# Layer 0 graph attention: 16 barriered steps of four units become one block of 64 units

### What is the reference?

```python
# x: (32, 256, 128) float32, adj: (256, 256) of zeros and ones, W: (128, 384), four heads of 32
def _L0_gnn_ref(h, W, adj):
    ...
    qkv = h @ W
    ...
    q, k, v = (qkv[0], qkv[1], qkv[2])
    mask = jnp.where(adj == 0, -jnp.inf, 0.0)
    scores = jnp.einsum('bhid,bhjd->bhij', q, k) / np.sqrt(HEAD_DIM) + mask
    attn = jax.nn.softmax(scores, axis=-1)
    out = jnp.einsum('bhij,bhjd->bhid', attn, v)
    return out.transpose(0, 2, 1, 3).reshape(Bn, Nn, OUT_DIM)
...
x = x + _L0_gnn_ref(_layernorm(x, axis=-1), L0_gnn_W, adj)
# seven more blocks of the same form (layernorm, block, add) follow
```

### What was edited?

The loop over steps and its barriers go; the 64 units run in one unrolled block with one set of counting semaphores. The scores of a unit are issued two units ahead, the product with v one unit behind the transposes. The projections of a later step are issued a piece per unit (key, value, turn of the normalized rows, query), through one PSUM bank. The tiles of q, k, v, the turned probabilities and the outputs get two buffers. The second half of the turned probabilities is now copied by VectorE in place of ScalarE. The scores still have one set of four PSUM banks. The order on TensorE and VectorE, cut to the core:

```diff
-        def body(i, s, other):
-            with nc.Block() as block:
...
-                    scores(0)
-                    for u in range(UNITS):
-                        if u + 1 < UNITS:
-                            scores(u + 1)
-                        pe.wait_ge(s["probs_ready"], H * (u + 1))
...
-                        if u == 1:
-                            ln_tensor(core, pe, s, VB)
...
-                        nc.scalar.activation(pT[:, 4:8, :].rearrange("p a b -> p (a b)"), PS[:, 1, :], ACT.Copy)\
-                            .then_inc(s["pT_right"], 1)
...
-        first_norm(core, sets[1])
-        steps(core, sets, STEPS, body)
...
+                def scores(u):
+                    n, t = u // G4, u % G4
+                    pe.wait_ge(s["lead_read"], 4 * n + 3)
+                    if u:
+                        pe.wait_ge(s["masked"], u)
...
+                def turned(u):
+                    pe.wait_ge(s["probs"], H * (u + 1))
+                    if u:
+                        pe.wait_ge(s["pT_left"], u)
+                        pe.wait_ge(s["pT_right"], u)
...
+                def attended(u):
+                    n, t = u // G4, u % G4
+                    pe.wait_ge(s["lead_read"], 4 * (n + 1))
+                    if u >= 2:
+                        pe.wait_ge(s["normed"], u - 1)
+                    for half in (1, 0):
+                        pe.wait_ge(s["pT_right" if half else "pT_left"], u + 1)
...
+                for u in range(UNITS):
+                    n, t = u // G4, u % G4
+                    if u:
+                        attended(u - 1)
+                    turned(u)
+                    if t == 0 and n + 1 < STEPS:
+                        key(n + 1)
+                    if t == 1 and n + 1 < STEPS:
+                        value(n + 1)
+                    if u + 2 < UNITS:
+                        scores(u + 2)
+                    if t == 2 and n + 2 < STEPS:
+                        turn(n + 2)
+                    if t == 3 and n + 2 < STEPS:
+                        query(n + 2)
+                attended(UNITS - 1)
...
+                for u in range(UNITS):
+                    n, t = u // G4, u % G4
+                    if u + 1 < UNITS:
+                        exponentials(u + 1)
+                    left(u)
...
+                def right(u):
+                    dve.wait_ge(s["pT_psum"], u + 1)
+                    nc.vector.tensor_copy(pT[:, u % 2, 4:8, :].rearrange("p a b -> p (a b)"), PS[:, PR, :])\
+                        .then_inc(s["pT_right"], 1)
...
+                for u in range(UNITS):
+                    n, t = u // G4, u % G4
+                    if t == 0 and n + 2 < STEPS:
+                        stats(n + 2)
+                    if t == 1 and n + 2 < STEPS:
+                        scaled(n + 2)
+                    if u:
+                        added(u - 1)
+                    right(u)
+                    inverse(u)
+                    if t == 0 and n + 1 < STEPS:
+                        key(n + 1)
+                    if u + 2 < UNITS:
+                        masked(u + 2)
+                added(UNITS - 1)
```

More of the change, by code:

```diff
@@ L217, in stage_l0_gnn @@
     SCALE = 1.0 / float(np.sqrt(DH))
[L218 to L222, removed]
+    PL, PR, OUT, LEAD, SC = 0, 1, 2, 3, 4
+    UNITS = STEPS * G4
+    names = ["stats", "aggr", "var", "rstd", "xn", "lead_psum", "lead_read", "scores_psum", "masked", "max", "probs", "pT_psum",
+             "pT_left", "pT_right", "out_psum", "rinv", "normed", "x_done"]
     with ExitStack() as st:
-        sets = core.two_sets(st, "l0g", names)
+        s = sems(core, st, "l0g", names)
         W = core.sb(st, "l0g_w", [D, 3 * D])
         mask = core.sb(st, "l0g_mask", [PT, NT, N])
-        qT = core.sb(st, "l0g_qT", [D, TOK])
-        kT = core.sb(st, "l0g_kT", [D, TOK])
-        v = core.sb(st, "l0g_v", [PT, G4, D])
+        qT = core.sb(st, "l0g_qT", [D, 2, TOK])
+        kT = core.sb(st, "l0g_kT", [D, 2, TOK])
+        v = core.sb(st, "l0g_v", [PT, 2, G4, D])
         P = core.sb(st, "l0g_probs", [PT, 2, H, N])
-        pT = core.sb(st, "l0g_pT", [PT, H * NT, PT])
+        pT = core.sb(st, "l0g_pT", [PT, 2, H * NT, PT])
         nmax = core.sb(st, "l0g_nmax", [PT, 2, H])
[L233 to L236, removed]
+        rsum = core.sb(st, "l0g_rsum", [PT, 3, H])
+        rinv = core.sb(st, "l0g_rinv", [PT, 2, H])
+        o = core.sb(st, "l0g_o", [PT, 2, D])
+        xn, xnT = core.xn_all, core.xnT_all
+        load_block(core, [s], [(W[:, :], w["L0_gnn_W"])])
         with nc.Block() as block:
@@ L242, in _ @@
                 nc.vector.tensor_scalar(mask[:, :, :], core.adj[:, :, :], 0.0, NEG, ALU.is_equal, ALU.mult)
-        def body(i, s, other):
-            with nc.Block() as block:
[L247 to L260, removed]
-                    for t in range(G4):
-                        last = nc.tensor.matmul(PS[:, VB, t * PT:(t + 1) * PT], core.xnT[:, t * PT:(t + 1) * PT],
-                                                W[:, 2 * D:3 * D], start=True, stop=True)
[L264 to L277, removed]
-                    scores(0)
-                    for u in range(UNITS):
-                        if u + 1 < UNITS:
-                            scores(u + 1)
-                        pe.wait_ge(s["probs_ready"], H * (u + 1))
[L284 to L287, removed]
-                            for j in range(NT):
[L289 to L302, removed]
-                                                        start=(j == 0), stop=(j == NT - 1))
-                        last.then_inc(s["out_psum"], 1)
-                        if u == 1:
-                            ln_tensor(core, pe, s, VB)
[L308 to L325, removed]
-                        nc.scalar.activation(pT[:, 4:8, :].rearrange("p a b -> p (a b)"), PS[:, 1, :], ACT.Copy)\
-                            .then_inc(s["pT_right"], 1)
[L328 to L357, removed]
-                        nc.vector.tensor_tensor(
-                            o[:, :].rearrange("p (h d) -> p h d", h=H),
-                            PS[:, 2, 0:D].rearrange("p (h d) -> p h d", h=H),
-                            rinv[:, :].unsqueeze(2).to_broadcast([PT, H, DH]), ALU.mult).then_inc(s["out_used"], 1)
-                        dve.wait_ge(s["out_used"], u + 1)
-                        xt = X[:, i * G4 + u, :]
-                        nc.vector.tensor_tensor(xt, xt, o[:, :], ALU.add).then_inc(s["out_norm"], 1)
@@ L366, in stage_l0_gnn, with _, turn, query @@
-        first_norm(core, sets[1])
-        steps(core, sets, STEPS, body)
+        with nc.Block() as block:
+            @block.gpsimd
+            def _(pool):
+                for n in range(STEPS):
+                    pool.wait_ge(s["aggr"], G4 * (n + 1))
+                    if n:
+                        pool.wait_ge(s["xn"], G4 * n)
+                    nc.gpsimd.tensor_scalar(core.var[:, :], core.mv[:, :, 1], LN_EPS, None, ALU.add).then_inc(s["var"], 1)
+                    pool.wait_ge(s["var"], n + 1)
+                    nc.gpsimd.tensor_tensor(core.rstd[:, :], core.var[:, :], core.mhalf[:, :], ALU.pow).then_inc(s["rstd"], 1)
+            @block.tensor
+            def _(pe):
+                def turn(n):
+                    for t in range(G4):
+                        pe.wait_ge(s["xn"], G4 * n + t + 1)
+                        if n and not t:
+                            pe.wait_ge(s["lead_read"], 4 * n)
+                        last = nc.tensor.transpose(PS[:, LEAD, t * PT:(t + 1) * PT], xn[:, n % 2, t, :], core.ident[:, :])
+                    last.then_inc(s["lead_psum"], 1)
+                def query(n):
+                    pe.wait_ge(s["lead_read"], 4 * n + 1)
+                    nc.tensor.matmul(PS[:, LEAD, :], W[:, 0:D], xnT[:, n % 2, :], start=True, stop=True)\
+                        .then_inc(s["lead_psum"], 1)
+                def key(n):
+                    pe.wait_ge(s["lead_read"], 4 * n + 2)
+                    nc.tensor.matmul(PS[:, LEAD, :], W[:, D:2 * D], xnT[:, n % 2, :], start=True, stop=True)\
+                        .then_inc(s["lead_psum"], 1)
+                def value(n):
+                    pe.wait_ge(s["lead_read"], 4 * n + 3)
+                    for t in range(G4):
+                        last = nc.tensor.matmul(PS[:, LEAD, t * PT:(t + 1) * PT], xnT[:, n % 2, t * PT:(t + 1) * PT],
+                                                W[:, 2 * D:3 * D], start=True, stop=True)
+                    last.then_inc(s["lead_psum"], 1)
+                def scores(u):
+                    n, t = u // G4, u % G4
+                    pe.wait_ge(s["lead_read"], 4 * n + 3)
+                    if u:
+                        pe.wait_ge(s["masked"], u)
+                    b = t // NT
+                    for h in range(H):
+                        last = nc.tensor.matmul(PS[:, SC + h, 0:N], qT[h * DH:(h + 1) * DH, n % 2, t * PT:(t + 1) * PT],
```

(124 more changed lines are left out.)

### Where does the old version spend its time?

One profiled execution on the slowest core, in us unless ns is written; L12 is line 12 of the kernel. 1 busy time (PEld: TensorE's weight loads), 2 busy tenths in 40 slices (PEclk: granted clock), 3 DMA queues, 4 the chain that ended last, 5 costly groups with the idle time before them and its releaser, 6 DMA issues. The chain is left out here.

```text
span 6435.8 us, 86738 instructions
## 1 busy us (share of the span) xinstructions
PE 4624.3 (72%) x25942; PEld 3503.7 (54%) x25942; DVE 3872.6 (60%) x18520; ACT 1898.3 (29%) x4853; POOL 726.0 (11%) x957
## 2 busy tenths in 40 slices
PE   5777588888767776999888888888886010268585
PEld 4666366566544544888666666656564010146464
DVE  3333455555335554454788878878787999635223
ACT  2333233333224443455222222233232000012132
POOL 0000000000100000000111101100001000027332
PEclk6555688888888887999899999999898555699798
DMA  1000000000000001000000000000000000001355
GB/s 31 0 0 0 29 1 1 1 1 1 2 8 1 1 1 42 1 1 1 1 1 1 1 1 1 1 2 1 1 1 1 0 1 1 2 8 49 116 169 185
DMA packets 84797, 107.19 MB, mean 17 GB/s; under 512 B 13064, under 2 KB 64912, under 8 KB 84368
## 3 DMA queue, kind: packets, MB, share of 16 engines
q1 hardware_dynamic: 75152, 82.89, 4.3%
q0 software_dynamic: 9216, 19.19, 0.8%
HBM read 78.68 MB, written 23.37 MB: 16 GB/s over the span
## 5 line engine op out<-in xcount | busy, mean ns | idle before, releaser
L1945 PE MATMUL PS<-xnT,l2f_w 128*128 128x512 f32 x1024 | 555.7, 669 | 0.0
L1950 PE MATMUL PS<-l2f_w,l2f_hT 128*128 128x128 f32 x4096 | 537.7, 288 | 7.0 <-DVE l2f_acc L2101 7.0
L2019 ACT ACTIVATE l2f_hT<-PS,l2f_b 128x512 f32<-128x512 f32 x512 | 351.0, 686 | 565.2 <-PE PS L1945 544.7
L1950 PEld LDWEIGHTS PS<-l2f_w,l2f_hT 128*128 128x128 f32 x4096 | 498.3, 200 | 7.4 <-issue 7.4
L2900 POOL TENSOR_TENSOR hh_scalars<-hh_scalars,hh_half 128x1 f32<-128x1 f32 x256 | 169.8, 663 | 1457.5 <-DVE hh_scalars L2911 1457.5
L1654 PE MATMUL PS<-l2g_hT,l2g_wih 128*128 128x128 f32 (+3 forms) x1152 | 304.7, 417 | 12.0 <-DVE l2g_hT L1790 12.0
L1945 PEld LDWEIGHTS PS<-xnT,l2f_w 128*128 128x128 f32 x1024 | 191.5, 208 | 139.5 <-issue 139.5
L301 PE MATMUL PS<-l0g_v,l0g_pT 128*128 128x32 f32 x1024 | 223.4, 393 | 47.6 <-issue 35.1
L301 PEld LDWEIGHTS PS<-l0g_v,l0g_pT 128*128 128x128 f32 x1024 | 216.8, 322 | 71.0 <-issue 71.0
L1654 PEld LDWEIGHTS PS<-l2g_hT,l2g_wih 128*128 128x128 f32 x1152 | 220.4, 199 | 62.3 <-DVE l2g_hT L1790 20.1
L1710 ACT ACTIVATE l2g_gates<-PS,l2g_bias 128x128 f32<-128x128 f32 (+3 forms) x576 | 202.0, 423 | 157.7 <-PE PS L1660 120.0
(11 more groups left out here) (682 smaller groups left out, 11270.5 us busy)
## 6 DMA issues: line engine op xcount, KB each, us to landing
l3f_pk<-L_ffn_pack_dram SPq DMA_DIRECT2D x71, 580.0 KB, 3.9
l3f_xs<-routed_rows SPq DMA_DIRECT2D x71, 132.0 KB, 2.2
l3f_yb<-routed_y SPq DMA_DIRECT2D x32, 256.0 KB, 4.3
l2f_w<-L_ffn_W_dram SPq DMA_DIRECT2D x16, 256.0 KB
out_dram<-x_resident SPq DMA_DIRECT2D x16, 256.0 KB, 4.5
l0f_inw<-L_ffn_hy_in_w_T_dram SPq DMA_DIRECT2D x1, 2336.0 KB, 8.8
routed_y<-l3f_y,l3f_slot POOLq DMA_INDIRECT x142, 3.5
routed_rows<-l3f_rows,l3f_at POOLq DMA_INDIRECT x128, 2.3
```

The lines of the kernel that those rows point to most:

```text
L1945: nc.tensor.matmul(PS[:, 2 + k, :], w1[:, e, k * PT:(k + 1) * PT], core.xnT[:, :], start=True, stop=True).then_inc(s["h_psum"], 1)
L1950: last = nc.tensor.matmul(PS[:, e_bank(e), t * PT:(t + 1) * PT], hT[:, e % 2, k, t * PT:(t + 1) * PT], w2[:, e, k, :], start=(k == 0), sto ...
L2019: nc.scalar.activation(hT[:, e % 2, k, :], PS[:, 2 + k, :], ACT.Gelu, bias=b1[:, e, k:k + 1]).then_inc(s["gelu_done"], 1)
```

### How long did it take before?

| | before |
|---|---|
| median of three runs | 6423.12 us |
| profiled execution, its own time | 6437.63 us |
| span in the profile | 6435.8 us |
| TensorE busy | 4624.3 us (72%) |
| VectorE busy | 3872.6 us (60%) |
| ScalarE busy | 1898.3 us (29%) |
| mean granted TensorE clock | 0.828 |

### What was predicted before the run?

It took the stage (648 us) as bound by TensorE at its lower clock plus a gap per step; afterwards VectorE at 5.1 us, 64 units 330 us, plus 20 and 25 us, about 375 us, saving 273 us: 6150 us, range 6090 to 6320.

### Did it help?

The kernel now needs 5.3% less time.

The changed kernel takes 6081.44 us (median of four executions, 6066.38 to 6089.41) against 6425.02 us before; the ratio is 0.9466, 95% interval 0.9437 to 0.9495. It is faster by 344 us, 71 us more than forecast.

A forecast was written before the change was run, and what follows sets the result against it.

The forecast's parts named there:

- the clock would be the larger term: Attention stage: without the step's opening hole the raised clock stays up, TensorE needing about 4.4 us per unit.
- the waits at half clock: TensorE's 2 us of waits per unit go; all at half clock, 8.7 us per unit, 560 us for the stage, 90 less.
- why the clock was low: TensorE's clock falls after the window where it did nothing, 334 to 336 us, the step's opening chain.
- VectorE's time per unit: VectorE becomes the bound: 3.9 us per unit plus 0.69 us copy plus about 0.5 us waits, 5.1 us.
- fill, drain and clock: Stage: some 20 us to fill and drain, some 25 us of units before the clock rises.
- a rising clock: In the changed stage the clock, once raised to 1.00, was expected to stay up, as the new order has no hole.
- The slower case: VectorE, holding copy, mask and norm in one order, stalls TensorE over 2 us per unit at half clock: 6450 us; chance 0.02.

The follow-up runs named there:

- a hole of up to 6.24 us: The changed kernel with TensorE made to wait for four extra GpSimd power operations at the start of each of 15 steps; 6220.66 us against 6411.22 us before the change.

### Why was the prediction right in direction and too small in size?

**The main cause, shown.** TensorE hardly waits any more, with projections spread between its other matmuls, and so it pays the waits neither by their length nor by the clock. Before, it was busy 63.97 of 80 us at a granted clock of 0.54; after, 77.73 of 80 us at 0.98, and a unit went from 10.1 to 4.4 us. The two parts were separated by leaving the kernel before as it was and putting matmuls whose results nobody reads into its recurring waits: with the clock thus at 0.88 to 0.98 from 120 to 360 us and the barriers, the order and the copies unchanged, the kernel took 6242.15 us beside 6404.39 us, 162 us less, and its stage was 179 us shorter of the 335. That is at least the clock's share, since the waits were still there and not all of the stage ran at the full clock. The remaining 156 us came with the new order, which has useful work in place of the waits. The split depends on which is taken away first: the prediction took the waits first, at half clock, and estimated 90 us for them. One thing is not separated: wherever waits went, projections or matmuls like them came in their place, and no run took the waits away without that.

In this case the matmuls for nothing lifted the clock from 0.54 to 0.98 (200 to 280 us), but work without a wait did not always do so: before the change TensorE also worked 7.6 us without a wait at 0.50, as told below.

**Right: the clock would be the larger term.** The prediction gave 90 us to the waits at half clock and the rest, 183 us of 273, to the clock. The order of size held, 179 us to 156, with the clock taken first; the other order was not run.

**Half right: why the clock was low.** The prediction put the fall of the clock down to one place, the opening of a step, where TensorE does nothing for 2.65 us (start, length, engine, line, operation, idle before and what ended it):

```profile
336.41 1.84 PE L290 MATMUL PS<-ident,l0g_probs 128*128 128x128 f32 x8 [2.65 <-ACT l0g_probs L318]
```

With that place alone filled the kernel took 6338.16 us beside 6411.22 us and the stage was 70 us shorter: the clock then fell in the first unit instead, behind waits of 1.16 and 0.78 us. With matmuls in the other recurring waits too, in every unit between the transposes and the product with v and at the end of a step, the clock stayed at 0.88 to 0.98: the short waits kept it low as well, though their share is not measured by itself. The change did well because it fills both kinds. With the barriers gone and the projections spread, but the product with v put back straight behind the transposes, the kernel took 6392.75 us beside 6411.22 us: nearly all the gain was gone, with TensorE waiting 1.9 us per unit and a clock of 0.68 from 200 to 280 us. The windows of that run show the clock swing, 1.00 and 0.50 within one unit, around idle times of up to 3.1 us.

**The step that failed: VectorE's time per unit.** The prediction added the 3.9 us that VectorE was busy per unit, the 0.69 us of the copy it takes over and 0.5 us of waits, and made VectorE the bound at 5.1 us. The unit took 4.4 us (17.62 us per step). In a step whose clock stays up VectorE was busy 16.97 of the 17.62 us, 4.2 us per unit and not 4.6, and was idle 0.2 us per unit, not 0.5. The window of that step (its length, busy time of TensorE, weight loads, VectorE, ScalarE and GpSimd, then the granted clock):

```profile
202.86:220.48 17.62, 17.04 (x145) 13.87 (x145) 16.97 (x38) 11.77 (x40) 1.27 (x2) 1.00 0.01 2
```

The difference in busy time is overlap: from 200 to 280 us the durations of its records add up to 86.1 us for 76.03 us busy, as a record that need not wait often starts about 0.08 us before the last one ends. Before, where many operations stood behind a wait, 33.2 us of durations were 30.54 us busy. Nor was VectorE the bound by itself: TensorE was busy 17.04 us of the same step, 4.3 us per unit, close to the 4.4 us that the prediction gave it at the full clock, and with one copy put back on ScalarE VectorE was busy only 58.34 of 80 us, yet a unit took 0.58 us more. The 0.7 us between 5.1 and 4.4 are 44 us for 64 units.

**The second term that failed: fill, drain and clock.** The prediction set 45 us for them, of which 25 for units at half clock until it is raised. The stage runs from 37.2 us to 350.3 us, 313 us; 64 units of 4.4 us are 282, so 31 us are left. Some 20 us pass before the first transposes, at 57.53 us. One projection took 2.07 us at 55.66 us, the next, at 59.08, took 1.02 us: the clock was up before the first product with v, so hardly a unit was paid for its rise. What was paid came later: TensorE waits 0.53 us for VectorE's copy once per step, and in three of the twelve steps from 76.85 to 292.29 us the clock fell behind that wait for about one unit, 4 us in all; most of the rest went at the end, where the last units, without projections between them, ran at 0.71 from 320 to 340 us. This term makes 14 us and the one above 44 us of the 62 us by which the stage's forecast was off (273 saved for 335); the rest is rounding, 64 times 5.1 us taken as 330. The time of 6081 us fell just outside the range, whose lower end was 6090 us.

**What spoke against a rising clock.** From 312 to 314 us TensorE ran at 0.50 though it was busy 2.00 of 2.00 us. Had the clock stayed there after the change too, only the 90 us that the prediction gave to the waits would have been saved. That stretch was no accident: from 307.36 to 314.93 us TensorE worked 7.6 us without a wait, with no projection among its matmuls, and the clock was 0.50 throughout. What kept it there no run shows.

```profile
310.77 1.09 PE L203 MATMUL PS<-ident,xn 128*128 128x128 f32 x4
311.80 1.24 PE L273 MATMUL PS<-l0g_kT,l0g_qT 32*128 32x256 f32 x8
312.96 1.97 PE L290 MATMUL PS<-ident,l0g_probs 128*128 128x128 f32 x8
```

With projections in nearly every unit the clock did rise and mostly stayed up. So the clock did not stay at 0.50, but it was close: at the end of the stage, in the first unit without a projection, the clock fell behind waits of 0.34 and 0.33 us, while in nine of the twelve steps it outlived one of 0.53 us. Whether the projections between the units are needed for the clock, or only the waits had to go, stays open. Moving one copy back to ScalarE shows how little is needed: with waits of up to 0.9 us the clock was 0.87, a unit took 0.58 us more, and the kernel 6131.04 us.

**The slower case** needed VectorE to stall TensorE by over 2 us per unit. It did not happen (0.53 us was the longest wait for VectorE from 120 to 280 us), but it is not far: with the product put back behind the transposes VectorE stalled TensorE by 1.9 us per unit and up to 3.1 us. Even that kernel, at 6392.75 us, was no slower than the one before.

### What carries over to other kernels?

Where TensorE's granted clock is low, price each of its waits twice: by its length, and by the work behind it, if the trace shows that at a lower clock. Here a hole of up to 6.24 us cost 3.3 us beyond its length, and the eight transposes behind it took 1.97 us in place of 1.07. Filling the waits with matmuls for nothing is a quick test of how much the clock is worth (here 162 us), and a reordering that puts useful work there can gain both (here 344 us). Look for the waits that recur per unit and not only for the longest one: here the longest alone, filled, made the stage 70 us shorter, all of them 179 us. When adding up an engine that will run without gaps, its busy time from a profile with waits, plus the duration of what is moved to it, can come out too high: here that gave 4.6 us per unit, and 4.2 us were measured.

### What was not expected of the hardware?

More work made the kernel before faster: with eight matmuls per step whose results nobody reads it took 6242.15 us, without them 6404.39 us. Waits as short as 1.16 and 0.78 us, one behind the other, were followed by a clock of 0.50; a wait of 0.53 us was followed by the lower clock in three of twelve like steps, and not in the other nine. TensorE was busy 7.6 us on end and still ran at 0.50. A hole of up to 6.24 us once per step cost 3.3 us beyond its length: the clock mostly came back about one unit later (at 221.14 us the eight transposes behind the hole took 1.97 us, those one unit on 1.07 us) and fell again in some steps. And VectorE's records overlapped by 10 us in 80 us (86.1 us of durations in 76.03 us busy) once its operations followed each other without waits, beside 2.6 us before.
